# A recurrent layer on eight cores: another order in the first gate, and the root of 1 - a*a from GpSimd's squares

### What does this kernel compute?

```python
xn = layernorm(x)
gate, xa = split(xn @ w_in.T, 2)
xc = causal_conv4(xa) + b_conv
forget, inp = split(xc @ w_gates.T + b_gates, 2)
alpha = exp(-8 * softplus(forget_base) * sigmoid(forget))
beta = sqrt(1 - alpha**2 + 1e-6)
h = scan(h_t = alpha_t * h_{t-1} + beta * sigmoid(inp) * xc)
s = (gelu(gate) * h) @ w_out.T
logits = (xn @ sel_w.T + sel_b).reshape(2048, 1024, 8)
comp = xn @ comp_w[n].T + comp_b[n]            # 8 of them
ffn = comp[argmax(logits)] per token and channel
out = x + s * silu(ffn)
```

### Which lines change?

Of the gates: the exponential of twice the exponent (`ce2`) is gone; GpSimd squares the decay, and ScalarE runs the four exponentials of a pair of chunks first and then the four logarithms and roots. Of the first gate: its loop body is replaced by `first_gate`; the statistics of the second tile come after unit 4 in half 0 and still after unit 5 in half 1; four units instead of three begin together at unit 8; the first four weights are split ahead of the first norm's root; part of the third norm is moved behind the seventh output row. GpSimd's sum for tile 1 moves behind unit 3.

```diff
-PREB = 3
+PREB = 4
@@ tensor
-                    if u == V0[h] + 5:
+                    if u == V0[h] + 4 + h:
                         ln_rows(2 * h + 1)
@@ scalar
-            def ln_step(h, v):
-                t = 2 * h + 1
-                if v < 4:
-                    ln_sq(t, *((0, 3), (3, 5), (5, 7), (7, 8))[v])
-                if v == 5:
-                    ln_rstd(t)
-                if 5 <= v < 9:
-                    ln_x1(t, 2 * (v - 5))
-                    ln_x1(t, 2 * (v - 5) + 1)
+            def first_gate(h):
+                v, t = V0[h], 2 * h + 1
+                split_b1(v + 4)
+                split_b1(v + 5)
+                if h == 0:
+                    ln_sq(t, 0, 4)
+                    evict_gelu(h, 0)
+                    split_b1(v + 6)
+                    ln_sq(t, 4, 6)
+                    evict_gelu(h, 1)
+                    split_b1(v + 7)
+                    ln_sq(t, 6, KC)
+                    evict_gelu(h, 2)
+                    evict_gelu(h, 3)
+                else:
+                    evict_gelu(h, 0)
+                    split_b1(v + 6)
+                    evict_gelu(h, 1)
+                    split_b1(v + 7)
+                    ln_sq(t, 0, 4)
+                    evict_gelu(h, 2)
+                    ln_sq(t, 4, 6)
+                    evict_gelu(h, 3)
+                    ln_sq(t, 6, KC)
+                split_b1(v + 8)
+                split_b1(v + 9)
+                ln_rstd(t)
+                for m in range(4, 8):
+                    ln_x1(t, 2 * m - 8)
+                    ln_x1(t, 2 * m - 7)
+                    evict_gelu(h, m)
+                    if m in (5, 6):
+                        split_b1(v + m + 5)
...
-            def decay(h, k, tt):
-                r, j = 16 * h + 2 * k + tt, 2 * (k % 2) + tt
-                scalar.wait_ge(a_fg, r + 1)
-                if k < 2:
-                    scalar.wait_ge(v_xc, 16 * h + XORD.index((0, j)) + 1)
-                else:
-                    scalar.wait_ge(v_u, r - 3)
-                scalar.activation(Z(j), SF(k, j), AF.Exp,
-                                  scale=ce2[:, k:k + 1]).then_inc(a_e2, 1)
-                scalar.wait_ge(a_e2, r + 1)
-                scalar.activation(SF(k, j), SF(k, j), AF.Exp,
-                                  scale=ce[:, k:k + 1]).then_inc(a_al, 1)
-                scalar.activation(Z(j), Z(j), AF.Ln, scale=-1.0,
-                                  bias=vecs[:, C_ONEP:C_ONEP + 1]).then_inc(a_lnz, 1)
-                scalar.wait_ge(a_lnz, r + 1)
-                scalar.activation(Z(j), Z(j), AF.Exp, scale=0.5).then_inc(a_beta, 1)
+            def decays(h, k):
+                for q in range(4):
+                    r, j = 16 * h + 2 * k + q, q
+                    scalar.wait_ge(a_fg, r + 1)
+                    scalar.activation(SF(k, j), SF(k, j), AF.Exp,
+                                      scale=ce[:, k + q // 2:k + q // 2 + 1]).then_inc(a_al, 1)
+                for q in range(4):
+                    r, j = 16 * h + 2 * k + q, q
+                    scalar.wait_ge(p_sq, r + 1)
+                    scalar.activation(Z(j), Z(j), AF.Ln, scale=-1.0,
+                                      bias=vecs[:, C_ONEP:C_ONEP + 1]).then_inc(a_lnz, 1)
+                    scalar.wait_ge(a_lnz, r + 1)
+                    scalar.activation(Z(j), Z(j), AF.Exp, scale=0.5).then_inc(a_beta, 1)
...
             ln_sq(0, 0, KC)
-            split_b1(0)
-            split_b1(1)
+            scalar.wait_ge(v_s1, 2)
+            for u in range(NR):
+                split_b1(u)
             ln_rstd(0)
             for k in range(KC):
                 ln_x1(0, k)
-                if k < 2:
-                    split_b1(k + 2)
             for h in range(2):
-                for v in range(24):
+                first_gate(h)
+                for v in range(8, 24):
...
                     ln_rstd(2)
+                    for k in range(2):
+                        ln_x1(2, k)
                     split_b1(u + 6)
-                    for k in range(4):
+                    for k in range(2, KC):
                         ln_x1(2, k)
                     store_out(0, 6)
-                    for k in range(4, KC):
-                        ln_x1(2, k)
@@ gpsimd
+            def squares(h, k):
+                for q in range(4):
+                    r, j = 16 * h + 2 * k + q, q
+                    gpsimd.wait_ge(a_al, r + 1)
+                    if k < 2:
+                        gpsimd.wait_ge(v_xc, 16 * h + XORD.index((0, j)) + 1)
+                    else:
+                        gpsimd.wait_ge(v_u, r - 3)
+                    gpsimd.tensor_tensor(Z(j), SF(k, j), SF(k, j), OP.mult).then_inc(p_sq, 1)
...
-                if u == 1:
-                    add_x(1, 1, 3)
-                elif u == 3:
-                    add_x(1, 3, KC)
+                if u == 3:
+                    add_x(1, 1, KC)
...
                 elif W20[h] + NR <= u < W20[h] + 20 and (u - W20[h]) % 4 == 1:
+                    squares(h, (u - W20[h] - 5) // 2)
                     scaled(h, (u - W20[h] - 5) // 2)
                     scaled(h, (u - W20[h] - 5) // 2 + 1)
@@ vector
                     if h == 0 and m == 5:
                         ln_var(2)
-                        ln_scale(2, 0, 4)
+                        ln_scale(2, 0, 2)
                     if h == 0 and m == 6:
-                        ln_scale(2, 4, KC)
+                        ln_scale(2, 2, KC)
```

More of the change, by code:

```diff
@@ L217, in build @@
         ce = sb("ce", [P, KC])
-        ce2 = sb("ce2", [P, KC])
         hcarry = sb("hcarry", [P, KC])
@@ L375, in build @@
         a_xc1, a_fg, a_ig = sem("a_xc1"), sem("a_fg"), sem("a_ig")
-        a_al, a_e2, a_lnz, a_beta = sem("a_al"), sem("a_e2"), sem("a_lnz"), sem("a_beta")
+        a_al, a_lnz, a_beta = sem("a_al"), sem("a_lnz"), sem("a_beta")
         p_init, p_df, p_b2, p_s = sem("p_init"), sem("p_df"), sem("p_b2"), sem("p_s")
-        p_s1, p_cen, p_bx = sem("p_s1"), sem("p_cen"), sem("p_bx")
+        p_s1, p_cen, p_bx, p_sq = sem("p_s1"), sem("p_cen"), sem("p_bx"), sem("p_sq")
         v_init, v_s1, v_s2, v_var = sem("v_init"), sem("v_s1"), sem("v_s2"), sem("v_var")
@@ L1013, in _ @@
             scalar.wait_ge(a_init, 2)
-            scalar.activation(ce2[:, :], ce[:, :], AF.Copy, scale=-16.0).then_inc(a_init, 1)
-            scalar.wait_ge(a_init, 3)
             scalar.activation(ce[:, :], ce[:, :], AF.Copy, scale=-8.0).then_inc(a_init, 1)
@@ L1018, in _ @@
                               scale=S).then_inc(a_init, 1)
-            scalar.wait_ge(a_init, 5)
+            scalar.wait_ge(a_init, 4)
             ln_sq(0, 0, KC)
-            split_b1(0)
-            split_b1(1)
+            scalar.wait_ge(v_s1, 2)
+            for u in range(NR):
+                split_b1(u)
             ln_rstd(0)
@@ L1042, in _ @@
                         evict_xa(h, v - 16)
[L1043 to L1046, removed]
+                    if v < 20:
                         split_b1(V0[h] + v + NR)
@@ L1061, in _ @@
                         split_b1(u + i + NR)
-                    for kk in (k, k + 1):
-                        for tt in range(2):
-                            decay(h, kk, tt)
+                    decays(h, k)
                     for i in range(2, 4):
@@ L1453, in _ @@
             ln_scale(0)
-            vector.wait_ge(a_init, 5)
+            vector.wait_ge(a_init, 4)
             vector.wait_ge(v_init, 8)
```

### Where does the old version spend its time?

How to read it: one execution, slowest core, us unless ns; L and a number is a source line. 1 busy time by engine, 2 the same in 40 slices (tenths; PEclk the granted TensorE clock), 3 DMA queues, 4 the chain that set the end, 5 groups by cost and what they waited for, 6 DMA issues and landing times.

```text
span 2342.5 us, 31916 instructions; the slowest of 8 cores (2326.6 to 2342.5 us)
## 1 busy us (share of the span) xinstructions
PE 2263.0 (97%) x9744; PEld 1856.6 (79%) x9744; DVE 1210.2 (52%) x1666; ACT 813.7 (35%) x1046; POOL 1719.3 (73%) x904
## 2 busy tenths in 40 slices
PE   5899999999999999999898999999999999999998
PEld 3678888788888888888776888888888888887877
DVE  5765444454444444446548654445444444545475
ACT  5642222222222222377246422232222222223860
POOL 6348987987898798745473588889889887985651
PEclk8999999999999999999877999999999999999999
DMA  6552332222223222454773432222223222226347
GB/s 182 145 141 91 98 100 74 90 85 82 96 90 99 72 99 82 130 158 144 227 242 116 144 117 72 90 92 89 72 91 108 72 91 102 79 72 206 111 140 227
DMA packets 94775, 270.62 MB, mean 116 GB/s; under 512 B 10512, under 2 KB 10640, under 8 KB 94608
## 3 DMA queue, kind: packets, MB, share of 16 engines
q1 hardware_dynamic: 80784, 243.40, 32.7%
q10 hardware_dynamic: 13824, 25.17, 3.1%
HBM read 234.98 MB, written 33.55 MB: 115 GB/s over the span
## 4 chain that ended last, share of the span: by engine, by line
PE 82%; ACT 4%; DVE 4%; DMA 3%; issue 3%; POOL 3%; SPq 1%; ACTq 0%; DVEq 0%; POOLq 0%
PE pg L656 25%; PE pg L658 25%; PE pg L722 16%; PE pg L725 16%; DMA wk<-ggD 1%; POOL bc L1119 1%; DMA wp<-wall 1%; POOL bx L1119 1%; DMA wk<-wall 0%; ACT bc L798 0%; DMA q<-pcD 0%; POOL wp L1107 0%; ACT wc L992 0%; DVE pg L1322 0%; DVE pg L1289 0%
## 5 line engine op out<-in xcount | busy, mean ns | idle before, releaser
L656 PE MATMUL pg<-q,bs 128*128 128x512 f32 x2272 | 892.9, 393 | 22.4 <-DVE q L1244 15.8
L658 PE MATMUL pg<-q,bs 128*128 128x512 f32 x2272 | 891.5, 392 | 0.0
L1119 POOL TENSOR_TENSOR bs<-wp,bs 128x1024 fp32r<-128x1024 f32 x156 | 377.7, 2429 | 210.8 <-ACT bs L798 210.7
L656 PEld LDWEIGHTS pg<-q,bs 128*128 128x128 f32 x2272 | 431.4, 190 | 118.2 <-issue 28.8
L658 PEld LDWEIGHTS pg<-q,bs 128*128 128x128 f32 x2272 | 431.6, 190 | 89.4
L1350 DVE SCALAR_TENSOR_TENSOR msk<-pg,selbd,sm 128x512 uint8<-128x512 f32 x192 | 144.1, 751 | 403.1 <-PE pg L658 402.7
L1119 POOL TENSOR_TENSOR bc<-wc,bc 128x1024 fp32r<-128x1024 f32 x128 | 307.6, 2403 | 56.6 <-ACT bc L798 56.6
L798 ACT ACTIVATE bs<-wp 128x1024 fp32r<-128x1024 f32 x156 | 164.9, 1058 | 526.2 <-POOL wp L1107 436.9
L798 ACT ACTIVATE bc<-wc 128x1024 fp32r<-128x1024 f32 x128 | 135.7, 1060 | 593.4 <-POOL wc L1132 511.7
L1107 POOL TENSOR_TENSOR wp<-wp 128x1024 f32<-128x1024 f32 x112 | 266.7, 2405 | 11.5 <-DMA wp<-wall 11.5
L1119 POOL TENSOR_TENSOR bx<-wc,bx 128x1024 fp32r<-128x1024 f32 (+1 forms) x128 | 233.3, 1846 | 0.0
(11 more groups left out here) (170 smaller groups left out, 3363.4 us busy)
## 6 DMA issues: line engine op xcount, KB each, us to landing
wp<-wall SPq DMA_DIRECT2D x200, 512.0 KB, 4.4
wc<-wall SPq DMA_DIRECT2D x128, 512.0 KB, 4.3
wk<-wall SPq DMA_DIRECT2D x24, 512.0 KB, 5.5
ggD<-wp ACTq DMA_DIRECT2D x32, 256.0 KB, 3.6
pcD<-sm SPq DMA_DIRECT2D x16, 512.0 KB, 3.9
gD<-sm ACTq DMA_DIRECT2D x32, 256.0 KB, 3.1
wk<-pcD SPq DMA_DIRECT2D x32, 256.0 KB, 6.3
wk<-ggD SPq DMA_DIRECT2D x32, 256.0 KB, 5.8
```

What stands on the lines that cost most here:

```text
L656: tensor.matmul(bank[:, :], w1[:, k * P:(k + 1) * P], x1, start=(k == 0), stop=False)
L658: return tensor.matmul(bank[:, :], w2[:, k * P:(k + 1) * P], x2, start=False, stop=(k == KC - 1))
L1119: gpsimd.tensor_tensor(two, src, f32(one), OP.subtract).then_inc(p_b2, 1)
```

### How long did it take before?

| what | value |
|---|---|
| time, median of 3 runs | 2348.41 us (2347.61 to 2554.02) |
| profiled execution, its time | 2344.02 us |
| its span (slowest core, core 3) | 2342.5 us; cores 2326.6 to 2342.5 |
| TensorE, matmuls | busy 2263.0 us (97%) |
| GpSimd | busy 1719.3 us (73%) |
| VectorE | busy 1210.2 us (52%) |
| ScalarE | busy 813.7 us (35%) |
| chain that ended last | PE 82%, ACT 4%, DVE 4%, DMA 3%, issue 3%, POOL 3% |
| GpSimd, one operation on 128x512 f32 (L1129) | mean 1297 ns |
| ScalarE, one weight split 128x1024 (L798) | mean 1060 ns |

### What was expected?

TensorE was taken to bound the kernel, busy 97% of the span with 82% of the last-ending chain. Minus 7, minus 4 and plus 3 made about minus 8 from 2348.4: 2340 us, range 2326 to 2352.

### What happened to the run time?

Run time went up by 0.57%.

The changed kernel took 2364.57 us (median of 22 runs, 2349.92 at the lowest) where the kernel before took 2347.78 us (22 runs, lowest 2340.79). The ratio is 1.0057, 95% interval 1.0038 to 1.0076: slower by about half a per cent, 13 us. The medians in this document include disturbed runs, and the ratios leave them out. The profiled execution took 2354.46 us with a span of 2352.9 us on its slowest core, core 0.

A forecast was written before the change was run, and what follows sets the result against it.

The forecast's parts named there:

- even to plus 3 per half: First gate: an earlier norm chain against a later gelu for the fourth unit, net zero to 3 us lost per half.
- Four units at 3.6 us follow without pauses: First gate, from unit 8: once the late gelu has come, four units run back to back at 3.6 us each.
- The lead of the norm's chain: First gate: the norm's statistics no longer queue behind splits of late weights, so the chain starts about 6 us sooner.
- a way to lose: First gate: late gelu holds TensorE, clock falls, later forms start late; plus 8 us per half, about 2356; no separate chance.
- minus 7: Recurrent gates, last pair: earlier sigmoid moves up the weight split; 3 to 4 us per half plus a little clock.
- minus 4: Weights split sooner at the start and a shorter hold before the seventh output row: 2 us gained from each.
- GpSimd has room: Recurrent gates: GpSimd was said to have room for 5.2 us more work per pair of chunks.
- The two small gains: Weights split sooner at the start, and the shorter hold before the seventh output row: 2 us each.

### Why was the prediction wrong?

The change made the kernel slower by 0.57% (interval 0.38% to 0.76%), where a gain of about 8 us, to 2340 us, was forecast with a range of 2326 to 2352. That it would stay within 2% was right; the direction was not.

**The main cause is that four units instead of three begin together at unit 8.** Put into the kernel before alone, that number made it slower by 0.66% (interval 0.32% to 0.99%), and units 8 to 11 took 28.9 and 29.2 us in the two halves where they had taken 21.9 and 22.2. Taken out of the changed kernel, it brought 2344.13 us, 0.37% under the kernel before (interval 0.08% to 0.67%), and 24.1 and 24.2 us where the changed kernel took 30.9 and 32.1. That is 7 to 8 us per half either way, 14 to 15 in all. By their ratios to the kernel before, the changed kernel with and without the fourth unit lie about 22 us apart; where the rest of these comes from is not shown.

**The step that failed: "even to plus 3 per half" for the first gate.** One mechanism was named in the prediction: the fourth unit's bank becomes free only with the gelu behind the last normalized chunk, and then all four units follow. From unit 0 to unit 12 the kernel lost 4.6 us in half 0 and 8.1 in half 1 instead, for two reasons.

- The split behind the units was missed. "Four units at 3.6 us follow without pauses" ended the sum at the last of them. But all four split buffers are then in use until the units end together, so the next unit's weights are split only afterwards: 3.75 us of idle TensorE at unit 12 in both halves (medians of the cores), against 0.63 us in half 0 before. With three units, the fourth runs alone for a unit's time, and the wait was 0.63 us again. This is nearly half of the 7 us. The other half is the wait for one gelu more: 2.9 to 3.5 us.
- The lead of the norm's chain was counted as 6 us in both halves. Counted from the first matmul of unit 0, its root starts 7.2 us sooner in half 0 but 4.0 us in half 1 (medians of the cores, as are the next two). The gelu of unit 7, which has moved back behind the last chunk, therefore came 2.9 us sooner in half 0 and 0.5 us later in half 1.

The prediction also named a way to lose: a late gelu that holds TensorE until its clock falls, plus 8 us per half. (It put the time at 2356; by its own terms, minus 7, minus 4 and plus 16, it is 2353.) The late gelu is there, but the clock is not what made the loss. The granted clock does fall to the lower of its two levels, 1.2 GHz, while TensorE does little during the wait, and again after the wait for the split. The windows of core 0 of the changed kernel (us, busy us and matmuls, granted clock, DMA):

```profile
70.00:75.00 5.00, 1.45 (x3) 0.50 0.14 53
75.00:80.00 5.00, 1.94 (x5) 0.50 0.67 164
80.00:85.00 5.00, 5.00 (x18) 0.72 0.40 153
...
95.00:100.00 5.00, 2.07 (x5) 0.65 0.41 142
```

The first fall is in the kernel before too (core 3); the second is not:

```profile
75.00:80.00 5.00, 2.85 (x6) 0.50 0.30 105
80.00:85.00 5.00, 5.00 (x16) 0.64 0.16 54
...
95.00:100.00 5.00, 4.56 (x19) 1.00 0.58 157
```

Between the starts of units 8 and 12 the idle time of TensorE grew by 9.0 us in half 0 and 9.7 in half 1, and its working time, which a lower clock would lengthen (one matmul lasts 0.63 us in the rows at the lower level and 0.39 at the upper), went from 18.4 to 18.3 us and from 19.1 to 19.3 (medians of the cores). In the changed kernel with three units it was 18.1 and 17.5, so against that kernel up to 1.8 us of half 1 may be the clock's.

**The gates: minus 7 was forecast, and next to nothing came.** The prediction let the earlier sigmoid move up the weight split behind the last pair, and so shorten TensorE's wait for it. (It read 8.2 us of such waits; 1.7 of them lie at the start of half 0, so minus 7 took away all the others.) The shorter sequence on ScalarE is real: from the first exponential of the last pair to the sigmoid it took 10.36 us instead of 12.51. But "GpSimd has room" looked at its mean load. At the last pair GpSimd has the squares (6.30 us for four) ahead of the scaled products (6.40 us) and then the split on which TensorE waits, and that began only 1.05 us sooner relative to the first exponential. TensorE's wait for it was 3.5 us in both halves where it had been 3.4 (medians of the cores). What went is the wait of 1.1 us for the sigmoid, and the waits for the last products of the scan rose, from 2.1 to 3.5 us in half 0 and from 2.3 to 2.5 in half 1. In the changed kernel the first three units of the output product took 32.0 us in both halves (31.4 and 31.6 before). The gates' change alone, put into the kernel before, gave a ratio of 0.9987 (0.9943 to 1.0030), and 30.5 and 30.1 us for those units.

**The two small gains.** The weights split sooner at the start gave 1.6 us, from 29.1 to 27.5, in the changed kernel; two other measured kernels with this edit took 27.4 and 27.6, and two without it 29.0. The shorter hold in the output product cannot be told: that stretch fell from 42.0 to 38.1 us, but also to 38.7 and 39.0 in two kernels without that edit. How much of it is chance stays open.

### What carries over to other kernels?

When more units begin together to cover a wait, count what all of them hold until they end together: every bank must be free before the first row of work is complete, and every weight buffer stays taken, so the next unit starts without split weights. Here one unit fewer was a reserve that hid all but 0.63 us of the refill. Work moved to an engine with spare time on average still delays what is queued behind it there; look at the last pass of a stage, where the next stage waits for that same engine.

### What did the runs show of the hardware?

VectorE slowed beside GpSimd's work at the last pairs of the changed kernel. The product of two SBUF tiles (L1419, two of them in a row) took 3.45 us beside a split and the squares, and 4.17 beside the scaled products and the next split; the scan behind it took 3.38 beside that split:

```profile
1099.69 3.45 DVE L1419 TENSOR_TENSOR sm<-sm,wc 128x512 f32<-128x512 f32 x2
...
1107.41 0.69 DVE L1450 SCALAR_TENSOR_TENSOR qt<-qt,pg 128x512 fp32r<-128x512 f32 x1
...
1112.89 4.17 DVE L1419 TENSOR_TENSOR sm<-sm,wc 128x512 f32<-128x512 f32 x2
1116.98 3.38 DVE L1435 TENSOR_TENSOR_SCAN sm<-sm,hcarry 128x512 f32<-128x512 f32 x1
```

In the kernel before, the same products and scan:

```profile
1100.94 1.90 DVE L1399 TENSOR_TENSOR sm<-sm,wc 128x512 f32<-128x512 f32 x2
...
1113.72 1.30 DVE L1399 TENSOR_TENSOR sm<-sm,wc 128x512 f32<-128x512 f32 x2 [2.56 <-ACT sm L981]
1114.94 1.28 DVE L1415 TENSOR_TENSOR_SCAN sm<-sm,hcarry 128x512 f32<-128x512 f32 x1
```

There they took 1.90, 1.30 and 1.28 us. An operation with one of its inputs in PSUM (L1450) took 0.69 us beside the scaled products and 0.69 in the kernel before. The squares themselves took 6.30/4 = 1.58 us each instead of the 1.3 that the prediction used. With the gates' change alone put into the kernel before, the mean of all 32 products rose from 0.92 to 1.48 us (core 3 of each). On such pairs the Trainium skill says, in "SBUF — State Buffer", section "SBUF: two separate sides": a GpSimd operation and a VectorE operation with two SBUF inputs take a shared pair of ports in turn, each for its whole length. The trace agrees in kind: operations with two SBUF inputs grew, and L1450 did not. How much of each lengthening is the port was not tried.
